# Recurrence: diagonals of 49 to 118 cells take f0 and f1 by fp32 products and i, c, o from a sum split on two engines

**Profile.** The page is one execution under the profiler, slowest core; times in us unless marked ns, Lnnn a source line. Parts: engine busy times, 40 slices in busy tenths (PEclk is TensorE's granted clock), DMA queues, the critical chain, the costliest instruction groups (busy, mean ns, idle before and its releaser), DMA issues.

```text
span 2007.0 us, 48523 instructions
## 1 busy us (share of the span) xinstructions
PE 1826.0 (91%) x19476; PEld 1398.0 (70%) x19476; DVE 1649.3 (82%) x4721; ACT 1289.2 (64%) x2831; POOL 299.7 (15%) x390
## 2 busy tenths in 40 slices
PE   6999999999678765899999999999999999999974
PEld 2444444444223325789999989988899899999874
DVE  4899998886787774688887899999999987888874
ACT  2767677667314424677777767766666677777763
POOL 3334344333111112000000000000000000000001
PEclk9999999999799985899999999999999999999995
DMA  7677877764889988666434333333322334434556
GB/s 308 257 282 274 312 298 288 281 246 147 301 321 397 386 312 231 125 122 110 100 75 77 80 82 85 85 82 79 70 48 64 69 67 81 87 60 80 85 92 122
DMA packets 220098, 334.57 MB, mean 167 GB/s; under 512 B 133344, under 2 KB 171616, under 8 KB 215264
## 3 DMA queue, kind: packets, MB, share of 16 engines
q1 hardware_dynamic: 195008, 239.46, 35.8%
q0 software_dynamic: 17952, 66.85, 18.0%
q10 hardware_dynamic: 6912, 25.17, 3.1%
HBM read 188.68 MB, written 133.96 MB: 161 GB/s over the span
## 4 chain that ended last, share of the span: by engine, by line
PE 26%; DVE 26%; ACT 5%; issue 2%; DMA 2%; SPq 1%; POOL 0%; DVEq 0%; ACTq 0%; POOLq 0%
PE gates_ps L1143 18%; DVE ring L1273 5%; ACT tanh_c L1250 4%; DVE cell L1291 4%; DVE h_rows L1310 3%; PE gates_ps L1168 3%; DVE h_split L1322 3%; DVE kept_sum L1278 3%; DVE new L1284 3%; PE gates_ps L1151 2%; PE gates_ps L1164 2%; DVE hsum L1337 2%; DVE h_split L1313 2%; DMA out<-skewed_last 1%; DVE h_split L1301 1%
## 5 line engine op out<-in xcount | busy, mean ns | idle before, releaser
L1143 PE MATMUL gates_ps<-x_split,gate_w_split 128*128 128x76 f16 (+62 forms) x7050 | 519.1, 225 | 6.9 <-issue 3.6
L1143 PEld LDWEIGHTS gates_ps<-x_split,gate_w_split 128*128 128x128 f16 x7050 | 453.1, 99 | 13.3 <-issue 4.0
L1143 PE MATMUL gates_ps<-h_split,gate_w_split 128*128 128x56 f16 (+57 forms) x6804 | 398.7, 211 | 53.1 <-DVE h_split L1301 39.6
L1143 PEld LDWEIGHTS gates_ps<-h_split,gate_w_split 128*128 128x128 f16 x6804 | 342.1, 99 | 70.6 <-DVE h_split L1301 53.9
L323 PE MATMUL conv_ps<-x_in,ring 128*128 128x512 f32 x768 | 343.4, 600 | 6.6 <-POOL x_in L302 6.1
L1232 ACT ACTIVATE ring<-gates_ps,ps_scale 128x12 f32<-128x12 f32 (+58 forms) x470 | 282.3, 601 | 90.6 <-PE gates_ps L1143 63.4
L1250 ACT ACTIVATE tanh_c<-cell 128x4 f32<-128x4 f32 (+58 forms) x470 | 150.8, 321 | 279.9 <-DVE cell L1291 278.8
L1273 DVE TENSOR_TENSOR ring<-ring,cell 128x8 f32<-128x8 f32 (+58 forms) x470 | 210.3, 447 | 80.7 <-ACT ring L1232 77.1
L323 PEld LDWEIGHTS conv_ps<-x_in,ring 128*128 128x128 f32 x768 | 142.0, 190 | 172.8 <-issue 163.2
L359 ACT ACTIVATE gate<-conv_ps 64x1024 f32<-64x1024 f32 x128 | 130.4, 1019 | 169.4 <-PE conv_ps L323 168.3
L1119 POOL DMA_DIRECT2D out<-h_rows x34 | 41.3, 1215 | 1183.8 <-DVE h_rows L1310 883.8
(11 more groups left out here) (138 smaller groups left out, 2517.3 us busy)
## 6 DMA issues: line engine op xcount, KB each, us to landing
out<-h_rows POOLq DMA_DIRECT2D x31, 2048.0 KB, 14.1
x_in<-x_tiles SPq DMA_DIRECT2D x24, 2312.0 KB, 9.1
conv_scratch<-soft SPq DMA_DIRECT2D x32, 1024.0 KB, 5.2
x_slot<-x_res SPq DMA_DIRECT2D x48, 512.0 KB, 8.1
ring<-conv_scratch SPq DMA_DIRECT2D x48, 512.0 KB, 6.8
x_slot<-x_tiles SPq DMA_DIRECT2D x8, 2312.0 KB, 8.8
ring<-toeplitz SPq DMA_DIRECT2D x32, 512.0 KB, 3.8
out<-skewed ACTq DMA_DIRECT2D x32, 512.0 KB, 7.1
```

Of the source, the lines that this page charges most:

```text
L1143: return pe.matmul(gate_ps[g], w_split[:, w_half, part, GATES.index(g), :], rhs, start=start, stop=stop, skip_group_check=True)
```

**Timings so far.**

| what | value |
|---|---|
| median of three executions | 2010.64 us |
| profiled execution: its time, its span | 2008.8 us, 2007.0 us |
| busy: TensorE, VectorE, ScalarE | 1826.0, 1649.3, 1289.2 us |
| 780 to 1980 us of the span (recurrence): TensorE, VectorE, ScalarE busy of 1200 us | 1151.46, 1010.32, 852.54 us |
| 940 to 980 us (m under 73): TensorE, VectorE busy of 40 us | 40.00, 33.94 us |
| 1060 to 1100 us (fp32 products): the same | 40.00, 31.64 us |
| 1180 to 1220 us (m over 92): the same | 38.97, 36.88 us |
| granted TensorE clock, 860 to 1900 us | 1.00 |

**Computes.**

```python
f0 = sigmoid(pf0 + h_u @ uf0)          # h_u, c_u: the cell above
f1 = sigmoid(pf1 + h_l @ uf1)          # h_l, c_l: the cell to the left
hsum = h_u + h_l
it = sigmoid(pi + hsum @ ui)
ot = sigmoid(po + hsum @ uo)
cp = tanh(pc + hsum @ uc)
c = f0 * c_u + f1 * c_l + it * cp
h = ot * tanh(c)                       # p*: x @ w* + bias, x normalised
```

**Modification.** For m from 49 to 118 there is now one way. VectorE writes h in fp32 and the fp32 sum of the two neighbours. TensorE takes f0 and f1 by one fp32 product each on h. ScalarE, between the tanh of the candidate and the sigmoid of o of the next step, rounds the sum to fp16; VectorE, between the two sums and the cell of the next step, subtracts to get the rest in fp16. Then nine fp16 products give i, c and o. Up to 48 cells and from 119 nothing changes. In steps: 96 had the straight way (49 to 72), 80 the fp32 way (73 to 92), 104 the way with split sums (93 to 118).

```diff
-DIRECT = 72
-WHOLE = 92
+DIRECT = 48
+PARTED = 118
...
-        def whole(k):
+        def parted(k):
 
-            return summed(k) and DIRECT < diagonal(steps[k][0] + 1)[1] <= WHOLE
+            return summed(k) and DIRECT < diagonal(steps[k][0] + 1)[1] <= PARTED
+
+        def parted_through(k):
+
+            return sum(parted(q) for q in range(k + 1))
+
+        def after(t, k):
+
+            d, b0, b1 = steps[k]
+            j0, m = diagonal(d + 1)
+            return t[:, b0:b1, j0:j0 + m]
...
-                if before[k] is not None and whole(before[k]):
+                if before[k] is not None and parted(before[k]):
                     pe.wait_ge(h_done, H_STEP * (before[k] + 1))
                     for g, cells in zip(("f0", "f1"), neighbours(before[k])):
                         pe.matmul(gate_ps[g], w_full[:, GATES.index(g), :], cells,
                                   start=False, stop=True, skip_group_check=True)
-                    pe.wait_ge(sums_done, sums_through(before[k]))
+                    hi, lo = hsum[:, 0, b0:b1, i0:i0 + n], hsum[:, 1, b0:b1, i0:i0 + n]
+                    pe.wait_ge(total_hi, parted_through(before[k]))
+                    pe.wait_ge(total_lo, parted_through(before[k]))
                     for g in ("i", "c", "o"):
-                        pe.matmul(gate_ps[g], w_full[:, GATES.index(g), :], h_total[:, b0:b1, i0:i0 + n],
-                                  start=False, stop=True, skip_group_check=True).then_inc(gates_done, 1)
+                        product(g, 1, 0, hi)
+                        product(g, 1, 1, hi)
+                        product(g, 1, 0, lo, stop=True).then_inc(gates_done, 1)
                     continue
...
+                if k and parted(k - 1):
+                    act.wait_ge(sums_done, sums_through(k - 1))
+                    act.copy(after(hsum[:, 0], k - 1), after(h_total, k - 1)).then_inc(total_hi, 1)
                 act.wait_ge(gates_done, G_STEP * k + G_OUT)
...
+                if k and parted(k - 1):
+                    dve.wait_ge(total_hi, parted_through(k - 1))
+                    dve.tensor_tensor(after(hsum[:, 1], k - 1), after(h_total, k - 1), after(hsum[:, 0], k - 1),
+                                      ALU.subtract).then_inc(total_lo, 1)
                 cells(k)
...
-                if alternate(k) and not whole(k):
+                if alternate(k) and not parted(k):
                     kept_parts(k + 1)
                     h_sums(k)
```

More of the change, by code:

```diff
@@ L975, in stage3 @@
         sums_done = sem("sums_done")
+        total_hi = sem("total_hi")
+        total_lo = sem("total_lo")
         G_STEP, G_SIG, G_CAND, G_OUT = 3, 1, 2, 3
@@ L1029, in h_at @@
         def h_at(k):
-            if whole(k):
+            if parted(k):
                 return H_STEP * (k + 1)
@@ L1309, in h_and_its_high @@
                         dve.wait_ge(h_cleared, H_SLOTS + blk - HW // ROWS + 1)
-                dve.tensor_tensor(h_here(k), o, t, ALU.mult).then_inc(h_done, H_STEP if whole(k) else 1)
-                if d + 1 < DIAGS and not rounded_product(k) and not whole(k):
+                dve.tensor_tensor(h_here(k), o, t, ALU.mult).then_inc(h_done, H_STEP if parted(k) else 1)
+                if d + 1 < DIAGS and not rounded_product(k) and not parted(k):
                     dve.wait_ge(h_done, h_at(k))
@@ L1319, in h_low @@
                 here = slice(1 + i0, 1 + i0 + n)
-                if d + 1 < DIAGS and not whole(k):
+                if d + 1 < DIAGS and not parted(k):
                     dve.wait_ge(h_done, H_STEP * k + H_BOTH)
```

**Estimate beforehand.** TensorE was taken to bound the recurrence up to 92 cells, VectorE and TensorE together from 93. Savings of 14, 8 and 3 us, less 3 for the normalisation, sum to 22 us: 1988 us, range 1972 to 2004.

**Effect.** New time over old: 0.9923, so faster.

The changed kernel takes 1994.83 us (median of four runs, 1994.09 to 1995.52) against 2010.66 us: a ratio of 0.9923, 95% interval 0.9907 to 0.9939, or 15.8 us less. The forecast was 1988 us, 22 us less.

The account below looks back on a forecast made before the run.

Parts of the forecast that it names:

- 73 to 92 cells: three fp32 products become nine fp16 ones: 80 steps: TensorE offers 0.19 us a step, VectorE's added subtraction eats its 0.23 us slack; 0.1 us taken, 8 us in all.
- 93 to 118 cells: a wait goes, work comes: 104 steps: TensorE gains 0.21 us of work, loses a 0.37 us wait; loss at 118 cells, about 3 us saved in all.
- 49 to 72 cells: 24 fp16 products become nine and two fp32 ones: 96 steps: TensorE's step falls from 2.55 to 2.15 us, VectorE allows 2.3 to 2.35; nothing at 49, about 14 us saved.
- The normalisation of x on ScalarE: Steps where ScalarE also normalises x: its copy pushes back the tanh of the cell; 3 us taken off the saving.
- The way to a slower kernel: Late rounding and subtraction make TensorE wait about its saving up to 92 cells, 0.15 us longer in wide steps: 2025 us; slower 0.09.

**Why the prediction was right, and where its sum was off.**

The time, 1994.8 us, is in the range of 1972 to 2004, and the direction is right. The main cause of the gain is TensorE's shorter path at 73 to 118 cells. With the new way there alone, and 49 to 72 cells as before, the kernel already took 0.9911 of the time before (0.9894 to 0.9929); the whole change took 0.9923 (0.9907 to 0.9939).

- **73 to 92 cells: three fp32 products become nine fp16 ones.** The mechanism was right, the term too small. TensorE bounded these steps before and, from 80 cells on, still does where x isn't normalised: at 160 columns i, c and o fell from 0.81 to 0.62 us. (At 73 to 79 cells VectorE's work counts: there these steps fell from 2.51 to 2.35 us when its subtraction and TensorE's wait for it were left out.) With only these 80 steps changed the kernel took 0.9939 of its time (0.9918 to 0.9961), and they gave 9.7 us in its trace; 9.5 us in the changed kernel's, where 8 was forecast. The forecast let VectorE's added subtraction eat half of TensorE's 0.19 us. It did less: in the changed kernel with the normalisation of x cut to one column of each block the stretch gave 14.1 us, 0.18 us a step.
- **93 to 118 cells: a wait goes, work comes.** Right, a little small: 5.5 us against 3. At 96 cells TensorE had idled 0.37 us a step for VectorE's sum of the split parts; now it runs back to back, 2.99 us against 3.15. The forecast's own terms, 0.37 us of wait less 0.21 of added work, make these 0.16 us; it took 0.1. The price, two fp32 products for six fp16 ones, grows with the width, as forecast: 0.13 us a step gained at 93 to 98 cells, 0.03 at 105 to 111, and 0.03 lost at 112 to 118. The Trainium skill says on its page "FP8 and Floating Point Precision", under "TensorE Precision Notes", that true fp32 takes four passes through the array; the trace agrees, with 0.295 us for an fp32 product of 160 columns and 0.069 for an fp16 one, 4.3 times.
- **49 to 72 cells: 24 fp16 products become nine and two fp32 ones.** The largest term, 14 us, came out far too large: the steps gave 5.1 us, and 11.2 with the normalisation of x cut to one column of each block. That VectorE's round would stop the gain was right: at 70 cells the chain of the changed kernel runs through seven of VectorE's operations and the tanh, 2.33 us, where TensorE had 2.67. In one run TensorE didn't wait for the rest (the sum less its fp16 rounding) and took the rounded sum a second time: at 65 to 72 cells, in the two diagonals right behind those with normalisation, the steps hardly moved (2.296 to 2.282 us). With VectorE's subtraction, which makes the rest, left out too they fell to 2.199. Two sizes were off: the normalisation took 6.0 us here; and at 49 to 54 cells, where nothing was to be lost, the new way takes 2.11 us a step against 1.98. By the traces of the two kernels it loses 3.1 us at 49 to 60 cells and gains 8.3 at 61 to 72; a cut-over at 60 was not run.
- **The normalisation of x on ScalarE: 3 us allowed, 10.5 us measured.** This is the term of the sum that was most mis-sized; that the tanh of the cell would be pushed back was right. In four diagonals of eight ScalarE has a job of normalising ahead of that tanh, 0.93 us at 69 cells. Before, it cost nothing: cut to one column of each block, it left the kernel at 1.0000 of its time (0.9990 to 1.0011), as TensorE had set the pace. After the change the copy of the sum stands in the same queue and VectorE waits at once: 0.61 us for the tanh against 0.24 in other steps. With the same cut the changed kernel took 0.9856 of the time before (0.9841 to 0.9871), where uncut it takes 0.9923; from 49 to 92 cells its steps were 10.5 us faster, and only in those diagonals. How much of this is the copy's and how much comes of the shorter step was not tested apart.
- **The way to a slower kernel** that was named, TensorE waiting for the rounding and the subtraction, exists but is small: with TensorE's wait for the rest taken away the steps of 49 to 92 cells gave 7.0 us. At 65 to 72 cells it hardly set the pace, as said above, and from 93 cells on the time stayed (341.0 and 340.7 us).
- **Below 49 cells** the trace of the changed kernel is 5.3 us longer, in code that is the same. No term of the sum was for that. Most of it goes with stops of TensorE that end 1.2 to 1.6 us behind a 16 KB packet of an instruction queue (10.9 us of them against 6.1). Whether the change makes them longer is open: four traces with the new way at 49 to 72 cells have 306.5 to 312.0 us there, four without 304.7 to 307.1, and 2.1 of the 5.3 us were lost before the first changed step had run. So the worth of the new way at 49 to 72 cells is 5.1 us in its own steps and nothing that the times show in the kernel.

Put together by the two traces, the three stretches gave 20.2 us (unrounded), and gave 30.8 with the normalisation cut to one column; 20.2 and 0.5 us from 119 cells on, less the 5.3 us, leave 15.4 us in the recurrence. The medians differ by 15.8 us, the whole spans of these two traces by 13.7. So luck had a part in how near the sum came to what the changed steps gave, 22 us forecast and 20.2 measured: with the normalisation cut, two terms proved too small (8 us for 14.1, 3 for 5.5), and this made up for one that was too large (14 for 11.2) and for the price of the normalisation (3 for 10.5).

**What to carry to other kernels.**

When three in-order engines pass each other a recurrence, relief of the busiest is worth only the distance to the next one's round, and that round is to be added up from the starts of its operations, the waits for their results among them, for each size of the work. Ask too which jobs were free only because the busiest engine hid them: a job of about 0.9 us in every second diagonal, worth nothing before, cost 10.5 us once TensorE no longer set the pace alone. A cut-over by size is set best from the time per step of both ways at each size, and a stretch which hardly gains by itself may not gain the kernel anything.

**What was not expected of the hardware.**

- TensorE stopped in the middle of a run of equal products whose operands were there, at the same instruction in both kernels, for 1.41 us in one trace and 2.72 in another, and no wait for another engine shows. All 54 such stops of over 0.3 us in the recurrence end 1.2 to 1.6 us behind a 16 KB packet of an instruction queue. That its instructions came late is the likely reading, not a tested one.
- Operations of VectorE that don't depend on each other overlap: at 140 columns each lasts 0.30 us, but they start 0.21 to 0.22 us apart; one that needs the result before it starts 0.34 us behind (h and the sum, 1013.38 and 1013.72). An added operation that fills such a gap costs less than its duration: in these steps the cell starts 0.43 us behind the sum of the old cells (1014.52 and 1014.95) with the subtraction of 0.30 us in between, and 0.33 us behind it (1005.42 and 1005.75) in the run that leaves the subtraction out.
